# Two graph attention loops on one NeuronCore: lane order of the first, message buffers of the second, and the GpSimd memsets beside the gathers

## The chip, the cores and the metric

The kernel runs on one core of one Trainium2 chip. The metric is the device time of one execution in microseconds (us); the time before is the median of three runs.

## What is computed

Four layers run one after the other on 6250 nodes with 256 features: a graph attention layer, a slice-attention feed-forward layer, a second graph attention layer, and a routed mixture of 8 experts. The change is in the two graph layers. The first, cut to what matters:

```python
h = (x @ W.T).reshape(n, H, D)                    # H = 8 heads of D = 32 channels
alpha = einsum('ehd,hd->eh', h[src], a_src) + einsum('ehd,hd->eh', h[dst], a_dst)
enc = relu(edge_attr @ edge_W.T + edge_b).reshape(-1, H, D)
alpha = leaky_relu(alpha + sum(enc * h[dst], axis=-1), 0.2)
ex = exp(alpha - segment_max(alpha, dst)[dst])
attn = ex / maximum(segment_sum(ex, dst)[dst], 1e-10)
out = segment_sum(h[src] * attn[..., None], dst) + bias
```

There are 106,250 edges. The second graph layer has the same shape: a score per edge and head from two small projections (no edge term), a softmax over the edges of a destination node, and a weighted sum of the source rows.

## The kernel before

**The work units.** `sort_nodes` sorts the nodes by their number of edges and lays them in 49 tiles of 128 nodes. It also writes the tables that the first graph layer gathers from: `rows` in DRAM (272 numbers of a node: 256 features, 8 numbers that are 1.0 in a real row, 8 source scores) and `own` (the same, then 8 destination scores and the node's input x). A tile's edges are cut into chunks of one edge per node, and four chunks (C = 4) make a **record**: 128 nodes by 4 edges. Both graph layers walk over the same 232 records. The tiles have between 3 and 9 records each, and 49 records open a tile, 49 close one.

**The engines in `graph`, per record i.** SP (line 859) loads 8 KB of source indices into one of four slots. GpSimd (POOL in the rows) issues four indirect DMAs (line 896), each of which gathers 128 rows of 1088 B into one of the four slots of `rows`; it may do so once the messages of record i-4 have been made. After each gather it writes a spare tile, `beat` (line 902: 128x256 numbers that nobody reads), and waits for the previous such memset before the next.

In the first graph layer the 256 channels of a row lie **lane by lane**: channel w of all 8 heads, then channel w+1 of all 8 heads, so that one head's channels are 8 numbers (32 B) apart. VectorE (DVE) does, in this order: a sum over 34 terms for each chunk and head (line 1145), the leaky slope, the running maximum and the difference (1151 to 1154), at the close of a tile the division, residual and statistics of the previous tile (`finish`, lines 1122 to 1128 and 136), the edge products of record i+1 (line 1099), and the messages of record i (line 1112: the first 264 numbers of each gathered row times the exponentials; the eight 1.0s give the denominators). TensorE (PE) adds each chunk of the messages into the PSUM accumulator `pA` by a product with the identity (line 940), and encodes the edges of the next record into `pE` (line 929). ScalarE (ACT) takes the exponentials (1049, 1050), rescales the accumulator head by head when the maximum moved (line 1058, 8 instructions), and copies the source scores of the next record (line 1008), for which the reduce of line 1145 waits.

In the second graph layer there is no edge product and one message buffer. For a record that doesn't open a tile VectorE computes the difference, then waits for TensorE's sums of record i-1, rescales the accumulator (line 1118), and only then writes the messages (line 1112) into the buffer that those sums were read from.

What orders the work around the change is the program text: each engine runs its loop in that order, with semaphores between them; no planner is involved.

```python
pool.indirect_dma_start(out=rows[:, r, j, :], ...).then_inc(rows_in[r], 16)     # line 896
if not (first and r == 0 and j == 0):
    pool.wait_ge(beaten, 4 * C * u + C * r + j)
    pool.sem_inc(pace, 1)
pool.memset(beat[:], 0.0).then_inc(beaten, 1)                                   # line 902
```

Of the kernel before, what the change touches and what calls it, by code (L numbers as in the profile page):

```python
# [19 lines left out]
N = 6250  # L20
# [16 lines left out]
RW = D + 2 * H  # L37
MW = D + H
OW = RW + H
RX = OW + D  # L40
# [123 lines left out]
def sort_nodes(nc, K, ins, dr):  # L164


    with ExitStack() as stack:
# [6 lines left out]
        row = m.sb("p_row", [P, RB, OW])  # L174
# [85 lines left out]
        with nc.Block() as block:  # L260
            @block.sync
            def _(sp):
# [13 lines left out]
                sp.dma_start(dr["rows1"][N:NPAD, :], zrow[:, 0:RW]).then_inc(misc_out, 16)  # L276

                def kept(u):
                    for r in range(W):
                        sp.wait_ge(row_ok, W * u + (r + 1))  # L280
                        for l in lanes:
                            sp.dma_start(rows0[l, bass.ds(W * u + r, 1), :].rearrange("p a c -> p (a c)"), row[l, r % RB, 0:RW]).then_inc(row_out[r % RB], 16)
                            sp.dma_start(own0[l, bass.ds(W * u + r, 1), 0:OW].rearrange("p a c -> p (a c)"), row[l, r % RB, :]).then_inc(row_out[r % RB], 16)
# [3 lines left out]
                for l in lanes:  # L287
                    sp.dma_start(own0[l, :, OW:RX], x[l, :, :]).then_inc(x_out, 16)
# [5 lines left out]
                sp.wait_ge(misc_out, 48)  # L294
# [3 lines left out]
            def _(pool):  # L298
# [14 lines left out]
                pool.memset(row[:], 1.0)  # L313
# [11 lines left out]
                pool.memset(zrow[:, MW:RW], -BIG)  # L325
# [144 lines left out]
            def _(act):  # L470
# [6 lines left out]
                act.wait_ge(consts, 1)  # L477
# [15 lines left out]
                def rows(u, r, early):  # L493
# [287 lines left out]
def graph(nc, K, ins, dr, layer):  # L781
# [6 lines left out]
    with ExitStack() as stack:  # L788
# [11 lines left out]
        msg = m.sb(L + "msg", [Q, 2 if first_layer else 1, C, MW])  # L800
# [6 lines left out]
        beat = m.sb(L + "beat", [Q, 256])  # L807
# [19 lines left out]
        dd_ok = S("dd_ok"); pp_ok = S("pp_ok"); beaten = S("beaten"); cs_ok = S("cs_ok"); last_ok = S("last_ok"); acc_kept = S("acc_kept"); msg_ok = S("msg_ok"); acc_ok = S("acc_ok"); agg_ok = S("agg_ok"); x_ok = S("x_ok")  # L827
# [4 lines left out]
        by_head = lambda ap: ap.rearrange("p (w h) -> p h w", h=H)  # L832
# [20 lines left out]
        with nc.Block() as block:  # L853
# [31 lines left out]
            def _(pool):  # L885
                n2 = groups(pool, K)

                def gather(u, first):
                    for r in range(R):
# [5 lines left out]
                        for j in range(C):  # L895
# [1282 lines left out]
```

## Time and profile before

| | us |
|---|---|
| runs: median (lowest to highest) | 4688.25 (4683.5 to 4701.88) |
| the profiled execution, own time | 4671.34 |
| its span | 4669.6 |
| PE, DVE, ACT, POOL busy in it | 3154.1, 2513.1, 1203.0, 2919.9 |

The span is first to last instruction; 1.7 us of the execution's own time lie around it. A busy engine isn't necessarily the limit: the shares are read stage by stage below.

### The profile page before, as it was taken

The numbers are of one execution on the slowest core, as the hardware profiler recorded it, in microseconds if no ns is written. First come the engines' busy times: TensorE is split into PE (matmuls) and PEld (weight loads), VectorE is DVE, ScalarE is ACT, GpSimd is POOL, SyncE is SP. The second block draws the span as 40 slices with busy tenths as digits, with TensorE's granted clock in tenths as the row PEclk, the third lists the DMA queues.
The fourth block names the chain that finished last, engine by engine and source line by source line (L and its number), as shares of the span: only waits on it lengthen the run. The fifth ranks groups of instructions, "written<-read, shape, count | busy, mean of one in ns | idle before, by whom it ended". The sixth has DMA issues, their size and how long they took to land. (4 is left out here: it accounts for less than half of the span.)

```text
span 4669.6 us, 73094 instructions
## 1 busy us (share of the span) xinstructions
PE 3154.1 (68%) x12787; PEld 2256.1 (48%) x12788; DVE 2513.1 (54%) x5192; ACT 1203.0 (26%) x5204; POOL 2919.9 (63%) x4200
## 2 busy tenths in 40 slices
PE   4601676666766766798946565655555638999998
PEld 3400343333333333465834444444344427989987
DVE  4510899888988888785434444444444452111111
ACT  2300233333333333342311111111111023434333
POOL 5072888888888888200378888888888842333332
PEclk9955899999889899897966666666666669999999
DMA  8542333333333333200134333333343465666665
GB/s 196 159 123 63 89 91 90 91 90 91 91 89 89 89 90 91 41 0 2 55 87 95 94 95 96 94 94 95 92 96 93 96 187 151 177 169 179 168 170 138
DMA packets 292153, 488.35 MB, mean 105 GB/s; under 512 B 145282, under 2 KB 193360, under 8 KB 291592
## 3 DMA queue, kind: packets, MB, share of 16 engines
q0 software_dynamic: 127312, 325.61, 28.9%
q1 hardware_dynamic: 155903, 158.75, 11.6%
q10 hardware_dynamic: 8880, 3.34, 0.3%
q8 instruction: 21, 0.34, 0.0%
q14 instruction: 37, 0.30, 0.0%
HBM read 430.29 MB, written 57.70 MB: 105 GB/s over the span
## 5 line engine op out<-in xcount | busy, mean ns | idle before, releaser
L896 POOL DMA_INDIRECT g_rows<-rows,g_recs x1856 | 1783.0, 961 | 555.0 <-issue 312.2
L940 PE MATMUL g_pA<-g_msg,k_ident 128*128 128x264 f32 x3712 | 1260.3, 498 | 616.1 <-DVE g_msg L1112 375.4
L940 PEld LDWEIGHTS g_pA<-g_msg,k_ident 128*128 128x128 f32 x3712 | 873.7, 247 | 989.2 <-issue 818.1
L929 PE MATMUL g_pE<-g_ew,g_recT 128*128 128x512 f32 x932 | 544.1, 713 | 429.1 <-DVEq L1104 246.4
L1112 DVE TENSOR_TENSOR g_msg<-g_rows,g_pp 128x1056 f32<-128x1056 f32 (+1 forms) x464 | 577.9, 1245 | 186.7 <-DVEq L85 106.1
L902 POOL MEMSET g_beat<- 128x256 f32 x1856 | 610.7, 329 | 1.0
L1145 DVE TENSOR_REDUCE g_al<-g_prod 128x32 f32<-128x1088 f32 x232 | 491.3, 2118 | 122.7 <-DVEq L85 80.6
L929 PEld LDWEIGHTS g_pE<-g_ew,g_recT 128*128 128x128 f32 x932 | 180.1, 214 | 662.0 <-issue 370.9
L1956 POOL DMA_INDIRECT out<-e_ys,e_goal x102 | 160.4, 1572 | 488.1 <-issue 463.4
L1047 ACT ACTIVATE g_al<-g_mx 128x8 f32<-128x8 f32 x464 | 96.9, 209 | 1300.6 <-ACTq L85 757.7
L2009 PE MATMUL e_pY<-e_w,e_hT 128*128 x1632 | 374.4, 382 | 17.3 <-issue 16.5
L1998 PEld LDWEIGHTS e_pH<-e_xT,e_w 128*128 128x128 f32 x3264 | 382.9, 193 | 5.2
L1998 PE MATMUL e_pH<-e_xT,e_w 128*128 128x128 f32 x3264 | 383.2, 276 | 0.0
L2094 DVE TENSOR_TENSOR e_ys<-e_pY,k_x 128x256 f32<-128x256 f32 x102 | 43.3, 425 | 569.7 <-PE e_pY L2009 569.7
L1118 DVE TENSOR_TENSOR g_pA<-g_pA,g_cs 128x264 f32<-128x264 f32 x183 | 80.8, 442 | 470.1 <-DVEq L85 352.9
L2009 PEld LDWEIGHTS e_pY<-e_w,e_hT 128*128 128x128 f32 x1632 | 301.9, 190 | 66.0 <-issue 28.5
L1058 ACT ACTIVATE g_pA<-g_pA,g_cs 128x33 f32<-128x33 f32 x1464 | 278.2, 278 | 119.1 <-ACTq L85 101.6
L1099 DVE SCALAR_TENSOR_TENSOR g_prod<-g_pE,g_dall 128x1024 f32<-128x1024 f32 x232 | 283.2, 1221 | 17.4 <-DVEq L85 6.5
L1001 ACT ACTIVATE g_recT<-g_pRT 16x128 f32<-16x128 f32 x234 | 62.5, 267 | 743.3 <-ACTq L85 677.4
L2051 ACT ACTIVATE e_hT<-e_pH,e_b 128x128 f32<-128x128 f32 x816 | 222.4, 383 | 46.4 <-issue 43.4
L2038 ACT ACTIVATE e_xT<-e_pX,e_bl,e_gl 128x128 f32<-128x128 f32 x204 | 82.4, 454 | 507.5 <-PE e_pX L1981 507.5
L1538 POOL MEMSET f_bu<- 128x16 f32 x1 | 0.1, 112 | 296.2 <-POOLq L114 296.2
(417 smaller groups left out, 3502.1 us busy)
## 6 DMA issues: line engine op xcount, KB each, us to landing
e_w<-in_L_ffn_W SPq DMA_DIRECT2D x110, 1024.0 KB
g_rows<-rows,g_recs POOLq DMA_INDIRECT x1856
g_recs<-slots SPq DMA_DIRECT2D x468, 8.0 KB
tok<-e_xall SPq DMA_DIRECT2D x7, 910.0 KB
own<-p_row SPq DMA_DIRECT2D x50, 122.5 KB
rows<-p_row SPq DMA_DIRECT2D x50, 119.0 KB
p_x<-in_x SPq DMA_DIRECT2D x1, 5600.0 KB
own<-p_x SPq DMA_DIRECT2D x1, 5600.0 KB
```

Source lines behind the costliest of these rows:

```text
L896: pool.indirect_dma_start(out=rows[:, r, j, :], out_offset=None, in_=rows_d, in_offset=bass.IndirectOffsetOnAxis(ap=recs[:, r, 4 * j:4 * j ...
L902: pool.memset(beat[:], 0.0).then_inc(beaten, 1)
L929: last = t_.matmul(pE[:, c:c + 512], recT[:], ew[:].rearrange("p c d -> p (c d)")[:, c:c + 512], start=True, stop=True)
L940: last = t_.matmul(sums, K["ident"][:], msg[:, b, j, :], start=False, stop=(j == C - 1), skip_group_check=True)
L1058: last = s.activation(of[:, h, :], of[:, h, :], ACT.Copy, scale=cs[:, h:h + 1])
L1099: v.scalar_tensor_tensor(prod[:, :, 0:D], pE[:].rearrange("p (c d) -> p c d", c=C), 0.0, over(own, 1, C), ALU.max, ALU.mult).then_inc(cch, 1)
L1112: v.tensor_tensor(to, of, by, ALU.mult).then_inc(msg_ok, 1)
L1145: ch.link(v.reduce_sum(heads(sc), prod[:].rearrange("p c (w h) -> p c h w", h=H), axis=AX))
L1956: pool.indirect_dma_start(out=out, out_offset=bass.IndirectOffsetOnAxis(ap=goal_b[b][:, 0:1], axis=0), in_=ys[:, b, :], in_offset=None, bo ...
L1998: last = t_.matmul(pH[b][c][:, j, :], w1[:, b, k, units], xT[:, b, k, :], start=(k == 0), stop=(k == 1))
L2009: last = t_.matmul(pY[b][:], hT[:, b, k, :], w2[:, bass.ds(e, 1), k, :].rearrange("p a h -> p (a h)"), start=(k == 0), stop=(k == KC - 1))
L2051: last = s.activation(hT[:, b, c * HK + j, :], pH[b][c][:, j, :], ACT.Gelu, bias=b1[:, bass.ds(e, 1), c * HK + j])
```

## The change

First graph layer:
- The weights are no longer reordered on the host, so all rows lie **head by head**: one head's 32 channels are neighbours. The eight 1.0s leave the table; a row is 256 features, 8 source scores, 8 destination scores (still 272 numbers).
- The products `prod` are stored as 32 lines (chunk and head) of 34 neighbours, so the sum runs over neighbouring numbers.
- The messages on VectorE are 32x32 numbers in place of 1056. The denominators' exponentials are written straight into the message buffer by ScalarE, one more ACTIVATE per record; the exponential for VectorE comes ahead of the copy of the maximum.
- In `sort_nodes` one ACTIVATE copies a projected row where there were two.

Second graph layer:
- Two message buffers, chosen by the record's parity; VectorE writes the messages ahead of its wait for TensorE's previous sums and ahead of the rescale. A new semaphore holds TensorE back until the accumulator is rescaled.

Both: the memset of `beat` and the wait for it are gone.

```diff
-OW = RW + H
-RX = OW + D
+RX = RW + D
...
-                    s.activation(row[:, r % RB, 0:D], pH[r % 2][:, 0:D], ACT.Copy)
-                    s.activation(row[:, r % RB, MW:OW], pH[r % 2][:, D:RW], ACT.Copy).then_inc(row_ok, 1)
+                    s.activation(row[:, r % RB, :], pH[r % 2][:, 0:RW], ACT.Copy).then_inc(row_ok, 1)
...
-        msg = m.sb(L + "msg", [Q, 2 if first_layer else 1, C, MW])
+        msg = m.sb(L + "msg", [Q, 2, C, MW])
...
-            prod = m.sb(L + "prod", [Q, C, LW * H])
+            prod = m.sb(L + "prod", [Q, C * H, LW])
...
                             pool.indirect_dma_start(out=rows[:, r, j, :], out_offset=None, in_=rows_d,
...
-                            if not (first and r == 0 and j == 0):
-                                pool.wait_ge(beaten, 4 * C * u + C * r + j)
-                                pool.sem_inc(pace, 1)
-                            pool.memset(beat[:], 0.0).then_inc(beaten, 1)
...
                     pe.wait_ge(msg_ok, i + 1)
                     pe.sem_inc(pace, 1)
-                    if first_layer:
-                        pe.wait_ge(acc_ok, i + 1)
-                        pe.sem_inc(pace, 1)
+                    pe.wait_ge(acc_ok, i + 1)
+                    pe.sem_inc(pace, 1)
...
-                    aggregate(i, 0)
+                    aggregate(i, bass.ds(i % 2, 1))
...
                     take(act, dd_ok)
+                    if first_layer:
+                        s.activation(by_chunk_head(msg[:, bass.ds(i % 2, 1), :, :])[:, :, :, HD], dd[:, 0:C * H].rearrange("p (c h) -> p c h", h=H), ACT.Exp)
+                    s.activation(pp[:, 0:C * H], dd[:, 0:C * H], ACT.Exp).then_inc(pp_ok, 1)
                     s.activation(al[:, C * H:], mx[:], ACT.Copy)
                     if not opens:
                         s.activation(cs[:], dd[:, C * H:], ACT.Exp).then_inc(cs_ok, 1)
-                    s.activation(pp[:, 0:C * H], dd[:, 0:C * H], ACT.Exp).then_inc(pp_ok, 1)
...
-                        ch.link(v.reduce_sum(heads(sc), prod[:].rearrange("p c (w h) -> p c h w", h=H), axis=AX))
+                        ch.link(v.reduce_sum(sc, prod[:], axis=AX))
...
+                    take(dve, pp_ok)
+                    messages(i)
                     if opens:
-                        take(dve, acc_ok)
+                        take(dve, acc_kept)
+                        if not start:
+                            finish(t - 1)
                     else:
                         rescale()
-                    take(dve, pp_ok)
-                    messages(i)
-                    if opens and not start:
-                        finish(t - 1)
```

GpSimd, the body of the gather loop (either layer), before; the names are the gathered rows, the DRAM table and the indices:

```order
L896 DMA g_rows<-rows,g_recs 128x272
L900 REGISTER_ALU
L902 MEMSET g_beat 128x256
L896 DMA g_rows<-rows,g_recs 128x272
L900 REGISTER_ALU
L902 MEMSET g_beat 128x256
```

and with the change:

```order
L893 DMA g_rows<-rows,g_recs 128x272 x4
L890 REGISTER_ALU
L893 DMA g_rows<-rows,g_recs 128x272 x4
L890 REGISTER_ALU
L893 DMA g_rows<-rows,g_recs 128x272 x4
```

The four gathers of a record stand directly behind one another.

VectorE, a record within a tile of the second graph layer, before (g_al and g_mx are scores and their maximum, g_dd the difference, g_pA the accumulator, g_msg the messages):

```order
L1149 TENSOR_TENSOR g_al<-g_rows,k_sdst 128x32
L1151 SCALAR_TENSOR_TENSOR g_al<-g_al 128x32
L1153 TENSOR_REDUCE g_mx<-g_al 128x8
L1154 TENSOR_TENSOR g_dd<-g_al,g_mx 128x40
L1118 TENSOR_TENSOR g_pA<-g_pA,g_cs 128x8x33
L1112 ISA
L1112 TENSOR_TENSOR g_msg<-g_rows,g_pp 128x1056
```

and with the change:

```order
L1146 TENSOR_TENSOR g_al<-g_rows,k_sdst 128x32
L1148 SCALAR_TENSOR_TENSOR g_al<-g_al 128x32
L1150 TENSOR_REDUCE g_mx<-g_al 128x8
L1151 TENSOR_TENSOR g_dd<-g_al,g_mx 128x40
L1109 ISA
L1109 TENSOR_TENSOR g_msg<-g_rows,g_pp 128x1056
L1115 TENSOR_TENSOR g_pA<-g_pA,g_cs 128x8x33
```

The messages have moved ahead of the rescale.

TensorE, the sums of such a record, before:

```order
L940 MATMUL g_pA<-g_msg,k_ident 128x264 x4
L844 REGISTER_ALU
L844 COMPARE_AND_BRANCH
```

and with the change:

```order
L933 ISA
L933 MATMUL g_pA<-g_msg,k_ident 128x264
L933 ISA
L933 MATMUL g_pA<-g_msg,k_ident 128x264
L933 ISA
L933 MATMUL g_pA<-g_msg,k_ident 128x264
L933 ISA
L933 MATMUL g_pA<-g_msg,k_ident 128x264
```

The buffer's address is now computed ahead of each of the four products.

## Rows read from the trace of the kernel before

**Rows 1.** Busy time by stage: PE, PEld, DVE, ACT, POOL; then clock, DMA share, GB/s.

```profile
449.00:1925.00 1476.00, 1015.51 (x3003) 560.01 (x3004) 1286.37 (x1670) 497.62 (x2712) 1196.94 (x1856) 0.90 0.36 89
...
2353.00:3740.00 1387.00, 810.60 (x2127) 572.41 (x2128) 604.32 (x1577) 161.86 (x884) 1192.04 (x1856) 0.64 0.39 95
```

**Rows 2.** Timeline of POOL, second graph layer: start, duration, instruction [idle before it].

```profile
2910.70 0.95 POOL L896 DMA_INDIRECT g_rows<-rows,g_recs  x1 [0.21 <-issue]
...
2911.66 0.33 POOL L902 MEMSET g_beat<- 128x256 f32 x1
2912.15 0.95 POOL L896 DMA_INDIRECT g_rows<-rows,g_recs  x1 [0.16 <-issue]
```

**Rows 3.** Groups of instructions, 2353 to 3740 us: count | busy, mean ns | idle before.

```profile
L896 POOL DMA_INDIRECT g_rows<-rows,g_recs x928 | 889.1, 958 | 205.6 <-issue 161.7 <-DVE g_msg L1112 22.9 <-POOL g_beat L902 20.9
```

**Rows 4.** Timeline of POOL where gathers follow one another without a memset.

```profile
320.32 0.94 POOL L671 DMA_INDIRECT g_dall<-own,k_pt  x1 [0.30 <-issue]
```

**Rows 5.** Groups of the whole span: two runs of indirect scatters on POOL.

```profile
L1956 POOL DMA_INDIRECT out<-e_ys,e_goal x102 | 160.4, 1572 | 488.1 <-issue 463.4 <-DVE e_ys L2098 17.8 <-DVE e_wgt L2083 3.9
...
L1872 POOL DMA_INDIRECT out<-k_x,k_pt x49 | 48.8, 996 | 14.8 <-issue 14.8
```

**Rows 6.** Timeline of one record of the second graph layer.

```profile
2908.32 0.44 DVE L1118 TENSOR_TENSOR g_pA<-g_pA,g_cs 128x264 f32<-128x264 f32 x1 [3.42 <-PE g_pA L940]
2908.67 1.24 DVE L1112 TENSOR_TENSOR g_msg<-g_rows,g_pp 128x1056 f32<-128x1056 f32 x1
...
2910.06 3.86 PE L940 MATMUL g_pA<-g_msg,k_ident 128*128 128x264 f32 x8 [2.81 <-DVE g_msg L1112]
...
2914.31 0.44 DVE L1118 TENSOR_TENSOR g_pA<-g_pA,g_cs 128x264 f32<-128x264 f32 x1 [3.58 <-DVEq L85]
```

**Rows 7.** Timeline of one record of the first graph layer, within a tile.

```profile
919.05 2.12 DVE L1145 TENSOR_REDUCE g_al<-g_prod 128x32 f32<-128x1088 f32 x1
...
919.90 1.95 PE L940 MATMUL g_pA<-g_msg,k_ident 128*128 128x264 f32 x8
...
921.69 0.20 DVE L1154 TENSOR_TENSOR g_dd<-g_al,g_mx 128x40 f32<-128x40 f32 x1
921.92 1.22 DVE L1099 SCALAR_TENSOR_TENSOR g_prod<-g_pE,g_dall 128x1024 f32<-128x1024 f32 x1
...
922.53 1.52 ACT L1058 ACTIVATE g_pA<-g_pA,g_cs 128x33 f32<-128x33 f32 x8
...
923.26 1.98 PE L929 MATMUL g_pE<-g_ew,g_recT 128*128 128x512 f32 x4 [1.41 <-issue]
...
924.34 2.12 DVE L1145 TENSOR_REDUCE g_al<-g_prod 128x32 f32<-128x1088 f32 x1
```

**Rows 8.** Timeline of VectorE in the record that closes a tile, first graph layer.

```profile
1037.89 2.12 DVE L1145 TENSOR_REDUCE g_al<-g_prod 128x32 f32<-128x1088 f32 x1 [2.11 <-issue]
...
1041.33 0.61 DVE L1126 TENSOR_TENSOR k_x<-g_accf,g_den 128x256 f32 x1
...
1042.57 0.42 DVE L1128 TENSOR_TENSOR k_x<-k_x,k_gb 128x256 f32 x1
...
1046.91 2.12 DVE L1145 TENSOR_REDUCE g_al<-g_prod 128x32 f32<-128x1088 f32 x1 [1.06 <-DVEq L85]
```

**Rows 9.** Groups of VectorE, 449 to 1925 us.

```profile
L1145 DVE TENSOR_REDUCE g_al<-g_prod 128x32 f32<-128x1088 f32 x232 | 491.3, 2118 | 122.7 <-DVEq L85 80.6 <-issue 32.8 <-ACT g_prod L1008 5.5
```

**Rows 10.** Groups of VectorE in the slice-attention layer, 1925 to 2353 us.

```profile
L1386 DVE TENSOR_TENSOR f_sw<-f_lg,f_den 128x512 f32<-128x512 f32 x49 | 33.9, 692 | 8.7 <-DVE f_den L1382 8.6
...
L1372 DVE TENSOR_REDUCE f_top<-f_lg 128x8 f32<-128x512 f32 x49 | 33.6, 686 | 1.7
```

**Rows 11.** Timeline of TensorE, the record after a tile's close, first graph layer.

```profile
931.24 2.89 PE L929 MATMUL g_pE<-g_ew,g_recT 128*128 128x512 f32 x4 [4.11 <-DVEq L1104]
```

**Rows 12.** Groups of the whole span: an exponential of 32 numbers; register work on SP's queue.

```profile
L1050 ACT ACTIVATE g_pp<-g_dd 128x32 f32<-128x32 f32 x464 | 84.3, 182 | 0.0
...
L859 SPq FUSED_REGOPS  x460: 4/46/524, 456.5 to 3715.6; - x154
```

More of the change, by code:

```diff
@@ L173, in sort_nodes @@
         x = m.sb("p_x", [P, NT, D])
-        row = m.sb("p_row", [P, RB, OW])
+        row = m.sb("p_row", [P, RB, RW])
         norm = Norm(m, "p")
@@ L935, in aggregate @@
                     pe.sem_inc(pace, 1)
-                    if first_layer:
-                        pe.wait_ge(acc_ok, i + 1)
-                        pe.sem_inc(pace, 1)
+                    pe.wait_ge(acc_ok, i + 1)
+                    pe.sem_inc(pace, 1)
                     for j in range(C):
-                        last = t_.matmul(sums, K["ident"][:], msg[:, b, j, :], start=False, stop=(j == C - 1), skip_group_check=True)
+                        of = msg[:, b, j, :] if isinstance(b, int) else row_of(msg[:, b, j, :])
+                        last = t_.matmul(sums, K["ident"][:], of, start=False, stop=(j == C - 1), skip_group_check=True)
                     last.then_inc(agg_ok, 1)
@@ L1003, in lanes @@
                 def lanes(t, i, opens):
+                    to = prod[:].rearrange("p (c h) w -> p c h w", h=H)
                     if opens:
-                        s.activation(prod[:, :, MW:], over(row_of(dall[:, bass.ds(t, 1), RW:OW]), 1, C), ACT.Copy)
+                        s.activation(to[:, :, :, HD + 1], over(row_of(dall[:, bass.ds(t, 1), D + H:RW]), 1, C), ACT.Copy)
                     take(act, rows_ok)
-                    s.activation(prod[:, :, D:MW], rows[:, bass.ds(i % R, 1), :, MW:RW].rearrange("p a c w -> p (a c) w"), ACT.Copy).then_inc(lane_ok, 1)
+                    s.activation(to[:, :, :, HD], rows[:, bass.ds(i % R, 1), :, D:MW].rearrange("p a c w -> p (a c) w"), ACT.Copy).then_inc(lane_ok, 1)
                 def clear(keeps):
                     take(act, agg_ok)
-                    if keeps and first_layer:
+                    if keeps:
                         s.activation(accf[:], sums, ACT.Copy).then_inc(acc_kept, 1)
-                    elif keeps:
-                        s.activation(accf[:], sums, ACT.Copy)
                     s.activation(sums, sums, ACT.Copy, scale=0.0).then_inc(acc_ok, 1)
@@ L1049, in body @@
                         s.activation(cs[:], dd[:, C * H:], ACT.Exp).then_inc(cs_ok, 1)
-                    s.activation(pp[:, 0:C * H], dd[:, 0:C * H], ACT.Exp).then_inc(pp_ok, 1)
                     if opens:
-                        clear(not start)
+                        clear(vscale or not start)
                     elif first_layer:
@@ L1098, in products @@
                     own = row_of(dall[:, bass.ds(t, 1), 0:D])
[L1099 removed]
+                    to = prod[:, :, 0:HD].rearrange("p (c h) w -> p c h w", h=H)
+                    v.scalar_tensor_tensor(to, pE[:].rearrange("p (c h w) -> p c h w", c=C, h=H), 0.0, over(by_head(own), 1, C), ALU.max, ALU.mult).then_inc(cch, 1)
                 def released():
@@ L1117, in rescale @@
                     take(dve, cs_ok)
-                    v.tensor_tensor(by_head(sums), by_head(sums), over(cs[:], 2, HD + 1), ALU.mult)
+                    v.tensor_tensor(by_head(sums), by_head(sums), over(cs[:], 2, HD + 1), ALU.mult).then_inc(acc_ok, 1)
                 def finish(t):
```

42 lines of the change are left out of this document (20 added, 22 removed).

## The prediction, made before the changed kernel ran

> **What bounds the kernel now.** I read the busy times by stage first. The gathers run from 449 to 1925 us (first graph layer) and from 2353 to 3740 us (second) [rows 1]; the change touches next to nothing elsewhere, and these two stages are 2863 of the span's 4670 us. Each handles 232 records, so a record takes 1476 / 232 = 6.36 us in the first and 1387 / 232 = 5.98 us in the second.
>
> The second layer next, in the timeline of GpSimd. A gather takes 0.95 us, its memset 0.33 us, and from one gather to the next 1.45 us pass [rows 2]: gather, memset, 0.16 us of issue. Four make 5.8 us, 97% of the record's 5.98. In the groups, 928 gathers and memsets stand with 205.6 us of idle time, most of it (161.7 us, 0.17 each) this issue step; only 22.9 us are waits for messages [rows 3]. The second layer's pace is set by GpSimd, and no chain behind it can beat it. But the chain VectorE to TensorE is close: from one rescale to the next 5.99 us pass in the row shown, of which the sums take 3.86 us at the low clock level (the granted clock is 0.64 in this stage) [rows 1, 6].
>
> The first layer is another case. VectorE is busy 1286 of 1476 us, 87% [rows 1]. Within a tile the reduce of one record starts 5.29 us after the last one [rows 7]; in a record that closes a tile, 9.02 us [rows 8], as the division, the residual and the statistics come in and the queue waits 1.06 us more. 183 x 5.29 + 49 x 9.02 = 1410 us; the other 66 are scattered stalls. GpSimd needs 5.8 us for a record there too: less than the mean of 6.36, so VectorE leads, and GpSimd holds up only a long tile.
>
> **The change, part by part.**
>
> *Memsets away, second layer.* 928 memsets and the waits behind them go. What is left is a gather behind a gather, which the trace shows elsewhere: 0.95 us and 0.30 us of idle time instead of 0.16, 1.25 us from start to start [rows 4] (0.94 in the row shown). So the memset is worth 1.45 - 1.25 = 0.20 us (1.445 by 928 gathers: 0.19), not 0.33. Bounds: 1.11 us if the issue step stayed at 0.16 (0.95 + 0.16), 1.30 us as in the scatter run of L1872 ((48.8 + 14.8) / 49) [rows 5]. I take 1.25, the nearest row, since it too is a gather of 128 rows. 928 x 0.19 = 176 us; the ends give 311 and 135.
>
> *Messages ahead of the rescale, second layer.* Now from the rescale's start (2908.32) to the sums' start (2910.06) 1.74 us pass, the messages among them [rows 6]. With two buffers only the rescale (0.44) and a semaphore step (about 0.15, the gap from messages to sums) remain: 0.59 us. The chain falls from 5.99 to 4.84 us with the sums at the low clock. GpSimd's new pace is 4 x 1.25 = 5.0 us, still above it. So this edit earns nothing by itself: it is what lets the first one pay. If GpSimd's pace were the only change, the chain at 5.8 to 6.0 us would take most of the gain. TensorE pays for it with register work before each product; an item on SP's queue has a median of 46 ns [rows 12]. One such step lies on the chain, three are beside running products: 0.05 us, at worst 0.2, in a slack of 0.16 at the low clock. TensorE's new wait for the rescale has the router products of the closed tile behind it; nobody but ScalarE waits for those. I take off 6 us for records in which the chain leads: **170 us** for the second layer.
>
> *The reduce, first layer.* It takes 2118 ns for 1088 numbers that it reads 32 B apart [rows 9]; a reduce of 512 neighbours takes 686 ns [rows 10]. With the step from there that multiplications show ((1244 - 692) / 544 = 1.015 ns per number, the 1244 in rows 6 as 1.24) it should take 686 + 576 x 1.015 = 1270 ns. It saves 0.85 us. The division at a tile's close reads the same way: 0.61 us where 256 neighbours take 0.42 [rows 8], so 0.19 more. The Trainium skill ("SBUF — State Buffer", the section on Door 1, the note on cachelines) says that each access to a new 16-byte line costs extra; rows and rule agree for SBUF. For PSUM it gives lines of 8 bytes, by which ScalarE's rescale, 33 numbers 32 B apart before and neighbours after, would get faster too. By the rows I count nothing for that: VectorE's rescale of 264 PSUM numbers at the same step takes 0.44 us [rows 6], no more than neighbours cost. If the rule held for ScalarE, its 1.52 us would shrink and the first layer gain a little more.
>
> *The messages, first layer.* 1024 numbers for 1056: 0.03 us. Their second operand is now one exponential repeated over 32 neighbours, read from PSUM. The nearest row, a product whose operand repeats over 64 neighbours in SBUF, takes 692 ns for 512 [rows 10], the plain price. From above: the penalty of the reduce, (2118 - 1270) / 1088 = 0.78 ns per number, on 1024 numbers is 0.80 us. I take nothing.
>
> *ScalarE, first layer.* One more exponential, 182 ns long [rows 12], 0.1 us on the path since such instructions overlap.
>
> *Sum for the first layer.* On VectorE alone a record inside a tile falls from 5.29 to 4.41 us. It can't have all of that. From the end of the edge products (923.14) the encoding starts after 0.12 us, takes 1.98, the sums start 0.1 us later at the earliest and take 1.95 [rows 7]; with about 0.1 us to ScalarE, 1.52 of rescale, 0.3 for the scores and a step, the reduce starts 6.1 us after the products' end; then 1.27 + 0.72 + 0.05 + 1.22 us to the end of the products two records on: 9.3 us for two records, **4.65 each**. Another 0.1 for the exponential makes it 4.75: ScalarE's rescale waits for TensorE next. 183 x (5.29 - 4.75) = 99 us. The 49 closing records are VectorE's own: 49 x (0.85 + 0.03 + 0.19) = 52 us; the 1.06 us of its queue stay. Together **150 us**. Bounds: with all of VectorE's gain, 183 x 0.88 + 52 = 213; if the first record or two after a close run with a cold TensorE and gain nothing, 90 x 0.54 + 52 = 100. GpSimd's memsets cost nothing here, before or after: its new 5.0 us lies under the mean of 5.7.
>
> *The rest.* One ACTIVATE per row in `sort_nodes`, one DMA more, one big memset less: under 2 us beside DMA waits.
>
> Sum: 170 + 150 = 320 us. The profiled execution of 4671 us becomes 4351; the median of the runs, 17 us above it, 4688 - 320 = **4368 us**, faster by 6.8%.
>
> **The rivals.**
>
> *A. The issue step stays at 0.16 us.* Gathers 1.11 us apart, 4.44 us a record; then the chain of 4.84 us (less at the high clock) sets the pace. For it: after a memset the step is 0.16. Against it: every gather behind a gather has 0.30. 232 x (5.98 - 4.84) = 264 us in place of 170: 4274 us.
>
> *B. TensorE stays warm at the tile's close.* Now it idles 4.11 us there and the next encoding takes 2.89 us instead of 1.98 [rows 11], a fall to the low one of its two levels (1.2 and 2.4 GHz; the stage's mean is 0.90 [rows 1]). The idle time shrinks by 0.85 + 0.19 us to 3.1. If that is no longer enough for the fall, and the denser second layer keeps the high level too, the first layer loses its cold records: about 49 x 0.9 = 45 us more, 4323 us. The Trainium skill ("TensorE: Matmul & The Clock Gate", What's actually happening) has it that the throttled state is the default and activity releases it, which points this way.
>
> *C. The repeated operand from PSUM costs 0.80 us.* It takes back the reduce's 0.85: the first layer gains 20 us, 4688 - 190 = 4498 us.
>
> *D. The other side: gathers without a breath between them get longer.* The memset also spaces the gathers. If their descriptors can't be drained at 1.25 us, an indirect DMA takes what the expert layer's scatter shows, 1.57 us [rows 5], plus 0.30: 1.87 us, 7.5 us a record. It decides from 1.49 us per gather on (5.98 / 4). At 7.5 the second layer costs 232 x 1.5 = 350 us more, the first 232 x 1.1 = 260: 5300 us. Against it: the DMA share is 0.39 at 95 GB/s [rows 1], and the gathers of L671 move rows of 2144 B at 1.25 us.
>
> **How the numbers follow.** Forecast 0.67, A 0.10, B 0.12, C 0.06, D 0.03; 0.02 for no change, that stalls I haven't seen take the gain. A measurement of this kernel can tell about 0.5% (23 us) from no change. The range goes from 4688 - 213 - 220, which takes in B and nearly A, to 4688 - 100 - 120, the low ends of both sums: 4255 to 4468. It leaves out C, D and part of A. Faster: the forecast, A, B and C, 0.95; same 0.02; slower, D, 0.03.
>
> **What would show it.** Right: gathers 1.25 us apart in the second layer and a stage of about 1215 us there; the reduce at 1.27 us; 4.7 to 4.8 us between reduces inside a tile, with ScalarE's rescale waiting for TensorE; closing records at 8.0 us; a first layer of about 1325 us. Wrong: a gather longer than 1.0 us or messages longer than 1.25 us; reduces 5.29 us apart in spite of a short reduce; rescales in the second layer further apart than four gathers.

## The result, and the profile after

The changed kernel takes 5002.74 us (median of 10 runs, 4982.84 to 5037.81), the kernel before 4692.83 on the same chip: 1.0664 times as long, 95% interval 1.0634 to 1.0693. It is 310 us slower where 320 us less were forecast, and far outside the range.

Busy time by stage after the change, from first to last gather; the columns are those of [rows 1]:

```profile
448.00:2055.00 1607.00, 1072.00 (x2975) 586.02 (x2975) 1069.93 (x1657) 526.63 (x2906) 879.84 (x928) 0.85 0.33 81
2493.00:4044.00 1551.00, 700.35 (x2106) 497.17 (x2106) 615.67 (x1564) 163.52 (x879) 879.44 (x928) 0.70 0.35 84
```

From first to last gather the first graph now takes 1606 us (1460 before) and the second 1550 (1383): 146 + 167 = 313 us, the whole difference. Yet every engine is busy for a smaller share of each stage than before. The groups of the whole span show that what was to shrink did shrink:

```profile
L893 POOL DMA_INDIRECT g_rows<-rows,g_recs x1856 | 1759.4, 948 | 1497.6 <-DVE g_msg L1109 849.9 <-issue 548.3 <-DMA g_recs<-slots 99.4
L1142 DVE TENSOR_REDUCE g_al<-g_prod 128x32 f32<-128x1088 f32 x232 | 298.3, 1286 | 383.6 <-DVEq L84 210.5 <-issue 135.8 <-ACT g_prod L1002 28.9
L1109 DVE TENSOR_TENSOR g_msg<-g_rows,g_pp 128x1024 f32 (+3 forms) x464 | 572.3, 1233 | 203.4 <-DVEq L84 108.7 <-issue 70.4 <-ACT g_pp L1041 24.2
```

The reduce takes 1286 ns for 2118 [rows 9], a gather 948 for 958 [rows 3]. But GpSimd waits 849.9 us for VectorE's messages, where the groups of the kernel before gave it 104.6. The timeline of the second graph, all engines (a bracket: idle time before, and what ended it), shows how it comes to wait:

```profile
2796.78 2.04 PE L933 MATMUL g_pA<-g_msg,k_ident 128*128 x8 [1.06 <-DVE g_msg L1109]
...
2799.23 0.95 POOL L893 DMA_INDIRECT g_rows<-rows,g_recs  x1 [0.30 <-issue]
2799.26 0.19 ACT L1042 ACTIVATE g_al<-g_mx 128x8 f32<-128x8 f32 x1
2799.64 1.25 DVE L1109 TENSOR_TENSOR g_msg<-g_rows,g_pp 128x1056 f32 x1 [0.72 <-issue]
2800.48 0.95 POOL L893 DMA_INDIRECT g_rows<-rows,g_recs  x1 [0.30 <-issue]
...
2809.24 0.94 POOL L893 DMA_INDIRECT g_rows<-rows,g_recs  x1 [0.30 <-issue]
2812.45 0.39 ACT L1008 ACTIVATE g_accf<-g_pA 128x264 f32<-128x264 f32 x1 [12.99 <-ACTq L84]
...
2812.98 0.17 DVE L1119 TENSOR_SCALAR g_den<-g_accf 128x8 f32<-128x8 f32 x1 [12.09 <-issue]
...
2813.46 3.51 PE L933 MATMUL g_pA<-g_msg,k_ident 128*128 x8 [14.30 <-ACT g_pA L1009]
...
2818.94 0.94 POOL L893 DMA_INDIRECT g_rows<-rows,g_recs  x1 [8.76 <-DVE g_msg L1109]
```

While GpSimd issues nine gathers 1.25 us apart (2799.23 to 2809.24), the three computing engines stand for 12 to 14 us. Once the gathers pause they all move, and GpSimd then waits 8.76 us for them. The first to move is ScalarE (L1008). It waits for the semaphore of TensorE's sums, which end at 2798.82 by the record; the increment of that semaphore stands in the trace at 2812.33, 0.02 us before ScalarE takes it. VectorE waits for ScalarE's copy, and TensorE for ScalarE's clearing of the accumulator. In the same 14 us (2799 to 2813) SyncE's queue shows (minimum, median and maximum of one step, in ns):

```profile
L856 SPq FUSED_REGOPS  x3: 7/46/699, 2802.5 to 2813.0; - x3
L856 SPq MOVE g_recs<-slots x2: 616/657/698, 2803.9 to 2808.9; - x2
L856 SPq DMA_DIRECT2D g_recs<-slots x2: 699/704/709, 2805.3 to 2810.2; - x2
```

Over the whole execution the median of such a MOVE is 29 ns. So two things go wrong together. I counted both in the traces, between the first and last gather of each graph.

- **Slow steps.** I call a register, branch, semaphore or DMA-issue step of an engine's queue slow from 350 ns on; most slow ones take 0.6 to 0.7 us, and they come in clusters. SyncE, which relays the arrivals and loads the records, has 121 and 28 in the two graphs of the kernel before, 176 and 355 after; VectorE 0 and 5, then 17 and 59; TensorE none, then 0 and 69. Of the steps that SyncE starts within 1.3 us of a gather's start, about a tenth are slow during the first four gathers of an unbroken row, and over half from the ninth on.
- **Late signals.** I call TensorE's signal late when ScalarE or VectorE takes its semaphore more than 2 us after both the recorded end of TensorE's product and its own previous step. In the kernel before there are 34 and 32 such waits, 114 and 105 us in sum; after, 107 and 67, with 468 and 596 us, the longest 17.3 us. Where the trace has the increment (161 of the 174 waits after), it stands directly before the step that takes it, so it is the signal that is late and not the taker. TensorE's ends are modelled: the trace can't tell whether its products or only their signals are late. By the same measure, the signals of ScalarE, VectorE and SyncE to the computing engines and to GpSimd are hardly ever late: 2 waits after, both for a signal of ScalarE's.

SyncE's relay of a record's arrival adds something too: relays that came over 1 us after the landing make 27 and 13 us before, 101 and 126 after. Such waits overlap one another, and one costs time only where the chain behind it decides; so their sums show where the time is lost, not how much.

### The profile page after: what moved, and what is told of

Same layout as the page of the kernel before. It is cut to its first block and busy times, and to the rows that moved or that the text cites. A ratio compares the mean times of both kernels' runs of the same rounds, so it can differ in the third digit from the quotient of the medians.

```text
span 4982.4 us, 69244 instructions
## 1 busy us (share of the span) xinstructions
PE 3111.5 (62%) x12787; PEld 2212.7 (44%) x12788; DVE 2320.1 (47%) x5192; ACT 1237.8 (25%) x5387; POOL 2288.5 (46%) x2343
## 5 line engine op out<-in xcount | busy, mean ns | idle before, releaser
L893 POOL DMA_INDIRECT g_rows<-rows,g_recs x1856 | 1759.4, 948 | 1497.6 <-DVE g_msg L1109 849.9
L933 PE MATMUL g_pA<-g_msg,k_ident 128*128 128x264 f32 (+1 forms) x3712 | 1201.2, 479 | 1034.0 <-DVE g_pA L1115 367.6
L933 PEld LDWEIGHTS g_pA<-g_msg,k_ident 128*128 128x128 f32 x3712 | 836.6, 237 | 1404.6 <-issue 1249.2
L922 PE MATMUL g_pE<-g_ew,g_recT 128*128 128x512 f32 x932 | 568.5, 741 | 362.2 <-DVEq L1099 246.3
L1109 DVE TENSOR_TENSOR g_msg<-g_rows,g_pp 128x1024 f32 (+3 forms) x464 | 572.3, 1233 | 203.4 <-DVEq L84 108.7
L1142 DVE TENSOR_REDUCE g_al<-g_prod 128x32 f32<-128x1088 f32 x232 | 298.3, 1286 | 383.6 <-DVEq L84 210.5
L1041 ACT ACTIVATE g_pp<-g_dd 128x32 f32<-128x32 f32 x464 | 95.2, 205 | 924.6 <-ACTq L84 486.5
L1094 DVE SCALAR_TENSOR_TENSOR g_prod<-g_pE,g_dall 128x1024 f32<-128x1024 f32 x232 | 283.3, 1221 | 80.8 <-DVEq L84 45.3
L1940 POOL DMA_INDIRECT e_xs<-tok,e_at x102 | 100.4, 984 | 93.2 <-DVE e_at L2101 56.2
```

Source lines behind the costliest of these rows:

```text
L893: pool.indirect_dma_start(out=rows[:, r, j, :], out_offset=None, in_=rows_d, in_offset=bass.IndirectOffsetOnAxis(ap=recs[:, r, 4 * j:4 * j ...
L922: last = t_.matmul(pE[:, c:c + 512], recT[:], ew[:].rearrange("p c d -> p (c d)")[:, c:c + 512], start=True, stop=True)
L933: last = t_.matmul(sums, K["ident"][:], of, start=False, stop=(j == C - 1), skip_group_check=True)
L1094: v.scalar_tensor_tensor(to, pE[:].rearrange("p (c h w) -> p c h w", c=C, h=H), 0.0, over(by_head(own), 1, C), ALU.max, ALU.mult).then_inc ...
L1109: v.tensor_tensor(to, of, by, ALU.mult).then_inc(msg_ok, 1)
L1142: ch.link(v.reduce_sum(sc, prod[:], axis=AX))
```

## The experiments

All of them. "Before" is timed anew in each comparison. It took 4675 to 4693 us in those of the change, e1 to e8, e17 and e18, but 4813 and 4810 us in those of e9 to e12 and e13 to e16, which ran on other chips; so times are compared within a group and ratios across groups with care. Length of a graph: first to last gather; pitch: gather start to gather start, median. Late signals: the waits defined above, summed, in us. e9, e13 and e14 compute other numbers than the kernel should; they are there to be timed alone.

| run | time us | ratio to before (95%) | pitch us | slow steps SyncE | late signals us | graph 1, 2 us |
|---|---|---|---|---|---|---|
| before | 4692.83 | 1 | 1.44 | 121, 28 | 114, 105 | 1460, 1383 |
| change | 5002.74 | 1.0664 (1.0634–1.0693) | 1.25 | 176, 355 | 468, 596 | 1606, 1550 |
| e1 | 4680.06 | 0.9999 (0.9977–1.0021) | 1.44 | 122, 51 | 241, 337 | 1468, 1374 |
| e2 | 4868.81 | 1.0397 (1.0373–1.0421) | 1.25 | 152, 121 | 301, 180 | 1569, 1444 |
| e3 | 4679.05 | 0.9986 (0.9975–0.9998) | 1.44 | 104, 65 | 83, 319 | 1466, 1376 |
| e4 | 4686.59 | 1.0005 (0.9984–1.0026) | 1.44 | 133, 31 | 238, 127 | 1464, 1378 |
| e5 | 4974.8 | 1.0652 (1.0623–1.0682) | 1.255 | 161, 272 | 433, 625 | 1581, 1542 |
| e6 | 4940.08 | 1.0552 (1.0505–1.0598) | 1.25 | 174, 220 | 432, 520 | 1645, 1459 |
| e7 | 4853.68 | 1.0375 (1.0351–1.0399) | 1.25 | 164, 214 | 405, 413 | 1633, 1418 |
| e8 | 4915.52 | 1.0515 (1.0497–1.0534) | 1.66 | 3, 1 | 0, 0 | 1549, 1552 |
| e9 | 5019.46 | 1.0453 (1.0402–1.0505) | 1.25 | 166, 404 | 501, 566 | 1606, 1554 |
| e10 | 4764.59 | 0.9896 (0.9864–0.9928) | 1.26 | 121, 38 | 289, 364 | 1546, 1399 |
| e11 | 4748.55 | 0.9875 (0.9816–0.9935) | 1.49, 1.39 | 98, 133 | 155, 565 | 1445, 1479 |
| e12 | 4761.83 | 0.9902 (0.9869–0.9935) | 1.50, 1.39 | 105, 67 | 34, 250 | 1449, 1475 |
| e13 | 4468.27 | 0.9296 (0.9275–0.9317) | 3.09, 1.56 | 1, 2 | 0, 0 | 1408, 1205 |
| e14 | 4121.46 | 0.8569 (0.8551–0.8588) | 2.46, 1.38 | 9, 16 | 0, 4 | 1259, 1029 |
| e15 | 4710.1 | 0.9791 (0.9769–0.9813) | 1.49, 1.44 | 121, 67 | 158, 465 | 1455, 1441 |
| e16 | 4722.0 | 0.9827 (0.9802–0.9853) | 1.50, 1.45 | 87, 41 | 14, 182 | 1449, 1433 |
| e17 | 4610.84 | 0.9849 (0.9834–0.9865) | 1.49, 1.44 | 68, 49 | 0, 343 | 1403, 1388 |
| e18 | 4675.78 | 0.9998 (0.9985–1.0011) | 1.44 | 121, 57 | 221, 331 | 1468, 1377 |

### The parts of the change: e1 to e4

The edits below are cut to the lines that matter. **e1**, the change with the memset and its wait put back:

```diff
                                                     ).then_inc(rows_in[r], 16)
+                            if not (first and r == 0 and j == 0):
+                                pool.wait_ge(beaten, 4 * C * u + C * r + j)
+                                pool.sem_inc(pace, 1)
+                            pool.memset(beat[:], 0.0).then_inc(beaten, 1)
```

> The changed kernel with the memset behind each gather and the wait for the previous one put back; all else as changed. Theory S (gathers that follow one another without a pause slow the register, branch and semaphore steps of the other engines' queues, which took 0.70 us in clusters in the changed kernel's trace where 0.02 to 0.06 us is usual): the clusters go, gathers come 1.45 us apart, the first layer keeps its shorter reduce (100 to 150 us), the second runs at 5.8 us a record: 4530 to 4600 us. Theory R (the rebuilt loops themselves are slower, through register work ahead of each of TensorE's products and the extra exponential): it stays above 4900 us.

**e2**, the kernel before without them (the same four lines deleted):

> The kernel before with the memsets and their waits taken out, nothing else. Theory S: slower than before, 4850 us or more, with slow steps in clusters on all queues. Theory R: no slower than before, 4600 to 4690 us, as the gathers have more room.

**e3**, the kernel before with the second graph's part alone (two message buffers, messages ahead of the rescale, TensorE's new wait), and **e4**, the change with its first graph and the second of before; both with memsets:

> The kernel before with only the second layer's two message buffers and messages ahead of the rescale; memsets stay. Theory S: GpSimd's pace of 5.8 us a record stays the bound, so within 0.5% of before, at best 40 us faster. Theory R: slower by 100 us or more, all of it in the second layer.

> The changed kernel's first layer (head by head), the second layer as before, memsets in both. Theory S: the reduce at 1.29 us shortens the first layer by 100 to 150 us: 4540 to 4590 us. Theory R: no gain or a loss in the first layer, as the records inside a tile wait for ScalarE instead.

Taking the memsets away costs 4.0% in the kernel before (e2) and 6.7% in the changed one. The changed second graph issues its gathers in longer unbroken rows: mostly 16, where e2 has mostly 4. So the missing memsets are what makes the change slow (e1 takes the whole loss back). Both rebuilt loops, one by one or together, are worth nothing measurable while the memsets are there; e1 and e4 missed the gain of 100 to 150 us that I had expected of the first graph's loop. VectorE's own instructions are as long with as without the memsets beside them (e2: 1245 ns for the messages, 1221 for the products, the same as before), so the memsets weren't in its way.

### What it is about the memset: e5 to e8, e10

e5 and e10 have one memset ahead of a record's four gathers and none behind a gather, 128x256 in e5 and 128x1024 in e10:

```diff
+                        if not (first and r == 0):
+                            pool.wait_ge(beaten, 4 * u + r)
+                            pool.sem_inc(pace, 1)
+                        pool.memset(beat[:], 0.0).then_inc(beaten, 1)
                         for j in range(C):
```

e6 and e8 are e1 with a memset of 128x1 and of 128x512. e7 has, behind each gather, no memset but a handshake:

```diff
+                            pool.sem_inc(beaten, 1)
+                            pool.wait_ge(beaten, 4 * C * u + C * r + j + 1)
+                            pool.sem_inc(pace, 1)
```

> The change with one memset of 128x256 ahead of each record's four gathers, in place of one behind each gather. Theory S (gathers back to back starve the other engines' queue steps, and any breath ends the episode): in the changed kernel 9% of SyncE's steps are slow within the first four gathers of a run and 53% to 76% from the ninth on, so a breath every fourth gather is enough. Slow steps on SyncE then fall from 355 to some 50 to 100 in the second graph, and the time to 4680 us or less; where GpSimd's pace was the bound the layers gain on top (5.2 us a record in place of 5.8), down to some 4580 us. Rival P (only the mean rate of the gathers counts): a quarter of the memsets takes away a quarter of the damage, some 4920 us.

> The change with a memset of 128x1 behind every gather and its handshake. Theory S: what counts is that GpSimd stops issuing for a moment, and the handshake with the memset's end still makes it; pace 1.35 to 1.45 us, slow steps as few as with the full memset (51 on SyncE in the second graph), time 4640 to 4690 us. Rival W (it is the work of the memset, the time that it holds GpSimd's port or its length, that spares the others): the slow steps come back, near 5000 us.

> The change with no memset, but with a semaphore increment of GpSimd's and its own wait for it behind every gather. Theory S: if the few register and semaphore steps already stop the issue for a moment, the slow steps go (under 100 on SyncE in the second graph) and the time is 4640 to 4700 us; if these steps run on while the gather is being issued, the gathers stay 1.25 us apart and nothing changes: 5000 us. Rival W (the write is needed): 5000 us even if the pace falls to 1.35 us or slower.

> The change with a memset of 128x512, twice as wide, behind every gather. Theory S: the breath of the narrower one was enough; the slow steps don't fall further (51 on SyncE in the second graph, 122 in the first), and the gathers' pace rises from 1.44 to some 1.65 to 1.8 us, so that GpSimd becomes the bound of both graphs: 928 x 0.2 to 0.35 us each, some 4900 us or more. Rival B (the waits of 2.6 to 7.6 us that are left in the first graph are starvation too, and more breath takes them away): the first graph stays at 1468 us or becomes shorter although the pace is slower.

> The change with one memset of 128x1024 ahead of each record's four gathers: the mean pace is that of the kernel before (3 x 1.25 + 0.95 + about 1.1 = 5.8 us a record), but the four gathers of a record are 0.30 us apart and then comes a pause of some 1.1 us. Theory S' (what counts is idle time between each two gathers, since a pause of 0.49 us once a record did nothing): slow steps stay at 150 or more on SyncE in the second graph, time above 4750 us. Rival P (the mean rate counts): as the change with its memsets, 51 and 122 slow steps, 4680 us. Rival L (only the longest pause of a record counts): better than both, below 4680 us.

GpSimd's timeline in e6 and in e8:

```profile
1001.65 0.95 POOL L894 DMA_INDIRECT g_rows<-rows,g_recs  x1 [0.19 <-issue]
1002.60 0.11 POOL L900 MEMSET g_beat<- 128x1 f32 x1
```

```profile
1003.26 0.54 POOL L900 MEMSET g_beat<- 128x512 f32 x1
1003.96 0.95 POOL L894 DMA_INDIRECT g_rows<-rows,g_recs  x1 [0.16 <-POOL g_beat L900]
```

In e6 the memset of 0.11 us and 0.19 us of idle time make the same 0.30 us that stand between two bare gathers: the small memset fits into time that passes anyway, and so does e7's handshake. My number for e6 (4640 to 4690 us) was wrong; e6 and e7 are 5.5% and 3.8% slower than before. Their second graphs are shorter than the change's by 91 and 132 us and their first ones longer by 39 and 27, at the same median pitch. Part of what differs stands in the traces: with more steps in GpSimd's own queue, that queue is hit as well. It has 54 and 288 slow steps in e6's two graphs and 171 and 471 in e7's, where the change has none, and in the second graphs 209 and 351 of the 927 pitches hold such a step, so that the gathers pause now and then by themselves. That such pauses are what shortens the second graphs isn't shown, and why the first ones are longer stays open.

What counts most is what stands **between the end of a gather and the next**. In the second graph of the changed loops SyncE has 214 slow steps or more where every gap is 0.30 us, whatever fills it (the change, e6, e7, e9); 51 and 57 at 0.49 us (128x256, e1 and e18); 1 at 0.70 us (128x512). In the first graph they go from 176 (the change) to 122 (e1) and to 3 (e8). Late signals vanish at 0.70 us, in both graphs; theory S had expected the slow steps not to fall any further there. The waits of GpSimd beyond its pitch went from 133 us in e1's first graph to 14 in e8's, as rival B had it, but at 1.66 us a gather both graphs are GpSimd's: 928 x 1.657 = 1538 of 1549 and 1552 us.

A single pause of 0.49 us per record does nothing (e5, my theory's 4680 us missed by 295). One of 1.1 us per record with the same mean pace as before leaves 38 slow steps and 1399 us in the second graph, but 1546 us in the first. So neither the mean rate nor the longest pause alone decides; the expectation for e10 named no case between, and it lies between. Its chip is one of the slower ones: there it is 1.0% faster than the kernel before, and how its graphs compare with that kernel's on the same chip wasn't traced.

### Traffic or issue: e9

```diff
-pool.indirect_dma_start(out=rows[:, r, j, :], out_offset=None, in_=rows_d,
+pool.indirect_dma_start(out=rows[:, r, j, 0:136], out_offset=None, in_=rows_d.rearrange("n (b c) -> (n b) c", b=2),
```

> The change, without memsets, with gathers that fetch half a row (544 of 1088 bytes, of other nodes than it should, the other half of the buffer zero), so that the messages and scores are other numbers; all instructions stay, one memset of VectorE's is added ahead of each graph. Theory S (GpSimd's own issuing does it, whatever the bytes): the gathers stay 1.25 us apart, SyncE again has some 350 slow steps in the second graph and the time stays near 4950 to 5000 us. Rival T (the gathers' traffic does it: 139 KB each 1.25 us is 111 GB/s, against 96 with the memsets and 84 with the double ones, where no slow step was left): with 56 GB/s no slow steps, both graphs at GpSimd's 1.25 us a gather or their chains, some 1200 to 1330 us each, total 4350 to 4500 us.

The row buffer's other half is set to zero once, ahead of each graph. The two graphs' windows in e9, columns as in [rows 1]:

```profile
464.00:2070.00 1606.00, 1054.57 (x2980) 581.14 (x2981) 1070.22 (x1658) 530.39 (x2923) 872.04 (x919) 0.86 0.22 41
2512.00:4066.00 1554.00, 703.01 (x2114) 501.23 (x2114) 616.98 (x1565) 161.72 (x877) 872.10 (x920) 0.70 0.22 43
```

43 GB/s in place of 84 in the second graph and a DMA share of 0.22 in place of 0.35; the large packets halve too, from 29,611 to 14,816 in the first graph. Slow steps and late signals stay: 404 slow steps on SyncE and 566 us of late signals in the second graph (355 and 596 in the change). So they don't need the traffic, and rival T's 4350 to 4500 us are out. That the traffic has no part at all isn't shown: e9 took the change's times, 1606 and 1554 us, on a chip where the kernel before is 120 us slower than on the change's, and its ratio to before is 1.045 where the change's is 1.066. What e9 leaves as it was is the number of gathers and their pace, so GpSimd's issuing of the gathers is what is left to blame; that is an argument, and no run isolates it.

A rival is that the queues wait for instructions to be fetched. The DMA queues of the changed kernel, from 540 to 2055 us and from 2560 to 4044 us, settle it as far as the trace records such fetches:

```profile
q0 software_dynamic: 41534, 120.58, 31.7%
q1 hardware_dynamic: 31104, 1.78, 1.3%
...
q0 software_dynamic: 42338, 122.93, 33.2%
q1 hardware_dynamic: 31392, 1.80, 1.3%
```

The queues named "instruction" (58 packets in the whole execution) have no packet in either stretch, while SyncE has 155 and 335 slow steps there.

### The loops by themselves: e13 and e14

Both kernels with two gathers a record, so that GpSimd is idle over half of the time (e13 is the kernel before and keeps its memsets; the edit is the same in e14):

```diff
-                    sp.wait_ge(rows_in[r], 16 * C * (u + 1))
+                    sp.wait_ge(rows_in[r], 16 * 2 * (u + 1))
...
-                        for j in range(C):
+                        for j in range(2):
...
+                v.memset(rows[:, :, 2:, :], 0.0).then_inc(w_zero, 1)
```

> The kernel before with two gathers a record instead of four (the last two chunks of the row buffer stay zero; the messages and scores of those are other numbers), memsets kept. GpSimd then needs 2.9 us a record and can't be the bound; no slow steps are expected. By the prediction's rows the loops' own lengths come out: first graph 5.29 us an ordinary record and some 9 us a closing one, 232 records, about 1410 us; second graph 5.8 us or less a record, 1300 to 1350 us.

> The change with the same cut, no memsets. Theory G (the prediction's sums for the loops are right, and only GpSimd's pace and its waits hid them in e1, e3 and e4): the first graph is 100 to 150 us shorter than in e13, reduce to reduce 4.75 us, the second 150 to 250 us shorter (chain 4.84 us a record), together 250 to 400 us. Rival C (the first graph's bound was never VectorE's queue but a chain over record load, transpose, encode and the closing record): the first graph gains under 50 us also without gathers in the way.

Windows of the two graphs, e13:

```profile
464.00:1873.00 1409.00, 994.71 (x2988) 557.65 (x2989) 1280.94 (x1662) 494.94 (x2695) 586.17 (x915) 0.91 0.19 47
2316.00:3522.00 1206.00, 749.96 (x2118) 534.33 (x2117) 595.39 (x1566) 157.19 (x877) 590.43 (x914) 0.70 0.22 54
```

and e14:

```profile
464.00:1724.00 1260.00, 963.41 (x2991) 542.70 (x2992) 1068.75 (x1664) 536.00 (x2933) 432.05 (x456) 0.93 0.21 52
2166.00:3196.00 1030.00, 650.72 (x2131) 463.83 (x2131) 612.76 (x1573) 158.13 (x882) 436.49 (x455) 0.79 0.25 64
```

The difference is 4468.27 - 4121.46 = 347 us; 149 of it in the first graph and 176 in the second are what the rebuilt loops are worth once the gathers neither pace nor starve them. The other 22 us lie outside the graphs, and I didn't trace them to a cause. Theory G holds, though e13's second graph was 1206 us where I had expected 1300 to 1350. With all four gathers and their memsets none of it reaches the end: in e1 GpSimd needs 928 x 1.44 = 1340 us for either graph, and 133 and 35 us of waits come on top.

### The width that pays: e11, e12, e15 to e18

e11 and e12 are the changed loops and those of before with 128x320 in the first graph and 128x192 in the second; e15 and e16 the same two with 320 and 256; e17 is e15 again and e18 is e1 again, together on one chip.

```diff
-        beat = m.sb(L + "beat", [Q, 256])
+        beat = m.sb(L + "beat", [Q, 320 if first_layer else 192])   # e15 to e17: 256
```

> The change with a memset behind every gather, 128x320 in the first graph and 128x192 in the second. By the widths run so far the pause is 0.28 us plus 0.82 ns a column: 0.54 us and 0.44 us, the pace 1.495 and 1.39 us. Theory S with a graded effect: the first graph has fewer slow steps than 122 and takes 928 x 1.495 = 1387 plus 40 to 70 us, 1430 to 1455 (1468 with 256 columns); the second is 928 x 1.39 = 1290 plus 50 to 120 us, 1340 to 1410 (1374). Together 4620 to 4700 us. If there is a threshold between 0.44 and 0.49 us, the second graph becomes as bad as without memsets (1550 us) and the time is 4830 us.

> The kernel before with the same two widths, 320 and 192. If the rebuilt loops are worth something once the starvation is off the path, this is slower than the changed loops with the same widths, by up to the 150 us forecast for the first graph; if GpSimd's pace and its waits are the bound in either, the two are within 15 us of one another.

> The changed loops with memsets of 128x320 in the first graph and 128x256 in the second. From e11's first graph (1445 us) and e1's second (1374 us), against 1460 and 1383 in the kernel before: 20 to 25 us less, ratio 0.990 to 0.997; on a chip where the kernel before is as slow as in the last comparison, up to 0.98.

> The kernel before with the same widths. If GpSimd binds both graphs, it is within 10 us of e15; if the rebuilt loops are worth something once slow steps are fewer, it is 15 us or more behind.

> The kernel of e15 again. If the comparison falls on a chip where the kernel before takes about 4680 us: first graph 1440 to 1455 us, second 1374 to 1385, ratio 0.995 to 1.000 to the kernel before. If it falls on one where that takes about 4810 us: 0.979 again.

> The kernel of e1 again, on the chip of e17. On a chip where the kernel before takes about 4680 us: 1.000 and at most 15 to 25 us behind e17. On one where it takes about 4810 us: 0.985 to 0.995, behind e17 by 20 to 50 us, if the wider pause of the first graph is what helped there; level with e17 if it was the loops.

e17 is the fastest kernel of them all with four gathers: 4610.84 us, 1.5% below before (interval 1.3 to 1.7%); by the two ratios (0.9849 / 1.0664 = 0.924) that is 7.6% below the change. It is 65 us faster than e18, and its first graph is 65 us shorter (1403 for 1468); I had expected 1440 to 1455, and e18 at most 25 us behind. GpSimd's groups in e17's first graph:

```profile
L894 POOL DMA_INDIRECT g_rows<-rows,g_recs x924 | 886.4, 959 | 161.9 <-POOL g_beat L900 141.9 <-issue 20.0
L900 POOL MEMSET g_beat<- 128x320 f32 x925 | 353.3, 382 | 0.4
```

Nearly all of its idle time is the 0.16 us behind a memset; only 20 us of waits beyond the pitch are left, where e18 has 131. Each gather costs 0.05 us more, 46 us in all, and 111 us of waits go: 65 us. The late signals of the first graph go with them, from 221 us in e18 to none.

Less is worse: 192 columns in the second graph gave 133 slow steps on SyncE and 73 on VectorE, and 1479 us (e11, between the two cases that I had expected), where 256 columns on a chip of the same kind take 1441 (e15). The loops of before with the same widths come within 13 us of the changed ones (e12 beside e11, e16 beside e15: 4722.0 and 4710.1 us, with intervals that overlap), so most of the gain is the width's. The kernel before with 320 columns wasn't run on a chip where it takes 4680 us. The width that is enough depends on the chip: e15 is e17's kernel on a slower one, and its first graph has 158 us of late signals where e17's has none, at 1455 us for 1403.

## Why the prediction was wrong

- **Gathers 1.25 us apart: right.** 0.948 and 0.30 us [rows 4]. Rival A's 0.16 us is out.
- **"928 x 0.19 = 176 us": the step that failed.** The memset was priced as time on GpSimd, and its removal as time won. It is also what keeps two gathers 0.49 us apart. Each pitch did fall by 0.19 us, but the overlap that the sum took for granted failed: at 0.30 us TensorE's signals come late (596 us of such waits in the second graph, 105 before) and SyncE's queue slows (355 slow steps for 28), the messages come later, and GpSimd waits for them. Without the memset the second graph is 167 us longer, not 170 shorter. Nothing in the rows that I chose spoke of the steps of the other queues; I had read only the median of SyncE's, 46 ns [rows 12], and not the maximum of 524 ns in the same row.
- **"GpSimd's memsets cost nothing here, before or after": wrong** in the first graph twice. Without them it gets 146 us longer; with them (e1) the 5.8 us of four gathers lie above the 5.7 us that I gave VectorE, so GpSimd, with its 133 us of waits on top, leads and hides the reduce's gain.
- **The first graph's loop: right by itself.** Reduce 1286 ns (forecast 1270), reduce to reduce within a tile 4.85 us in e14 (median; forecast 4.75), in closing records 7.97 (8.0), first graph 149 us shorter than in e13 (150). In the change itself the reduces inside a tile are 5.81 us apart: the stalls cover the gain. No price for the repeated operand: the messages of 1024 numbers take 1212 ns there. Rival C is out.
- **The second graph's chain: the mechanism right, the size off.** "From 5.99 to 4.84": without GpSimd in the way it is 1205 / 232 = 5.19 us before and 1029 / 232 = 4.44 after, the granted clock 0.70 and 0.79. It saves 0.75 us, not 1.15. The 5.99 us that I started from were the pace that GpSimd set, not the chain's own length, which in e13 is 5.19.
- **ScalarE's rescale** costs what it did, as counted: an ACTIVATE of 33 numbers has a mean of 277 ns on neighbours, 278 before, 32 B apart. The Trainium skill ("SBUF — State Buffer", the section on Door 1) gives PSUM lines of 8 bytes and names matmuls as what scattered access slows. I had asked whether that carries over to ScalarE; by the trace it doesn't.
- **Rival B**: in e14 the first graph's clock is 0.93, in e13 0.91, an encoding product has a mean of 675 ns in e14 for 704 in e13. Some of it is there; in the change the stalls leave no way to tell.
- **Rival D had the side and not the mechanism.** It had gathers get longer, by traffic that isn't drained, and decide from 1.49 us on. They got shorter, their pitch was 1.25 us, and with half the bytes the stalls stay (e9). Its chance of 0.03 was too low: the bounds of the memset's removal, 1.11 and 1.30 us a gather, left no room for a loss, and the row for 1.25 us [rows 4] comes from a stretch in which I hadn't read what the other queues did.

## What to carry to other kernels

An instruction whose result nobody reads may be there for its time: before it goes, compare the longest steps of the other engines' queues (not their medians) between stretches with and without it. An engine that issues indirect DMAs back to back can delay queue steps and signals of other engines, also those that it has no part in, and its own wait for them then looks like their slowness; a short pause behind each gather can cost less than it saves, and its width is worth a sweep. Where a gain doesn't arrive, thin out the suspected bound in both versions and compare those: that separates a wrong sum from a right sum that is covered.

## What the runs showed of the hardware

- While GpSimd issues gathers of 128 rows 0.30 us behind one another, queue steps of SyncE, VectorE and TensorE take mostly 0.6 to 0.7 us each, in clusters; the median of SyncE's steps is 29 and 46 ns in the two graphs of the same run. GpSimd's own queue is hit too where it has steps between the gathers (471 in the second graph of e7). At 0.49 us between gathers there are fewer, at 0.70 us nearly none (3 and 1 on SyncE).
- In the same stretches TensorE's semaphore increments come up to 17.3 us after the recorded end of its products, while of the other engines' only 2 waits of over 2 us stand in that run. Late ones are gone at 0.70 us between gathers (e8), at 0.54 us in e17's first graph, and with two gathers a record (e13, e14) but for one of 4 us.
- Half the bytes and half the large packets leave both in place (e9).
- 0.30 us pass between two indirect DMAs on GpSimd with nothing between them; a memset of 128x1 (0.115 us) or a semaphore handshake fits in without lengthening the median pitch.
- The effect differs between chips: the kernel before takes 4675 to 4693 us on some, about 4810 on others, and e15 on such a one needs 1455 us for the first graph where e17, the same kernel, needs 1403.
- What the queues and the signals wait for is not settled. The Trainium skill ("Runtime: NRT & Kernel Launch", Instruction fetch mechanics) says that a taken branch out of the fetched window stalls the queue for a fetch. Here a register step, a MOVE and a DMA issue in succession take 0.70 us each, and the DMA trace has no instruction packet in stretches with 155 and 335 slow steps of SyncE; so by what is recorded this isn't it.
